# Token graph: ScalarE scales ahead of its loads, norms and weight products move into the loop, and unread products are added on TensorE

**Profiler page.** One profiled execution on the slowest core, in us unless ns is written; L12 is line 12 of the kernel. 1 busy time (PEld: TensorE's weight loads), 2 busy tenths in 40 slices (PEclk: granted clock), 3 DMA queues, 4 the chain that ended last, 5 costly groups with the idle time before them and its releaser, 6 DMA issues.

```text
span 1027.5 us, 24935 instructions
## 1 busy us (share of the span) xinstructions
PE 940.1 (91%) x8968; PEld 610.1 (59%) x8968; DVE 778.6 (76%) x2259; ACT 506.3 (49%) x916; POOL 285.0 (28%) x401
## 2 busy tenths in 40 slices
PE   2888969986999999999999999999999999958995
PEld 1878959974555555555555555555555555435663
DVE  4588846676678888888888888888888887745886
ACT  0111233332555665566556555655565556535774
POOL 3000044412023322332233222322242224242443
PEclk9976589996999999999999999999999999978998
DMA  4255400000001000100010000000000000000112
GB/s 111 72 130 128 104 2 2 1 1 22 13 13 24 14 13 13 24 14 13 13 25 13 13 14 24 14 13 14 23 15 13 14 20 16 3 2 11 51 44 63
DMA packets 52853, 29.07 MB, mean 28 GB/s; under 512 B 41954, under 2 KB 44402, under 8 KB 52738
## 3 DMA queue, kind: packets, MB, share of 16 engines
q1 hardware_dynamic: 40194, 20.82, 8.4%
q10 hardware_dynamic: 12544, 6.71, 2.6%
HBM read 13.87 MB, written 4.19 MB: 18 GB/s over the span
## 4 chain that ended last, share of the span: by engine, by line
PE 67%; DVE 5%; ACT 2%; issue 2%; POOL 0%; SPq 0%; DMA 0%; POOLq 0%; ACTq 0%; DVEq 0%
PE bank L1054 13%; PE bank L1066 12%; PE bank L1073 11%; PE bank L1042 9%; PE bank L1028 7%; PE bank L1058 3%; PE bank L1043 3%; PE bank L1010 2%; PE bank L1018 2%; DVE c_qk L1257 2%; PE bank L1364 1%; PE bank L1371 1%; DVE c_qk L1269 1%; ACT c_qk L1318 1%; PE bank L1003 1%
## 5 line engine op out<-in xcount | busy, mean ns | idle before, releaser
L950 ACT ACTIVATE c_p<-bank 128x1024 f32<-128x1024 f32 x256 | 248.2, 1021 | 252.0 <-PE bank L1058 252.0
L804 DVE TENSOR_REDUCE c_nmax<-bank 128x4 f32<-128x512 f32 (+3 forms) x512 | 226.5, 486 | 57.8 <-PE bank L1043 55.8
L744 POOL TENSOR_TENSOR c_oz<-c_oz,c_gs 128x256 f32<-128x256 f32 x128 | 78.3, 644 | 488.2 <-DVE c_gs L846 488.2
L1054 PE MATMUL bank<-c_qk 32*128 32x512 f32 x1024 | 146.9, 643 | 0.4 <-DMA c_qk<-c_nmax_t 0.4
L1042 PE MATMUL bank<-c_kbd,c_qk 128*128 128x512 bf16 (+3 forms) x512 | 139.8, 313 | 1.9 <-DVE c_nmax L804 1.6
L1066 PE MATMUL bank<-c_p,c_v 128*32 128x512 f32 x1024 | 136.4, 604 | 4.0 <-ACT c_p L950 3.9
L1073 PE MATMUL bank<-w_sel,c_om 128*128 128x84 f32 x1024 | 138.2, 278 | 0.8 <-DVE c_om L813 0.8
L1073 PEld LDWEIGHTS bank<-w_sel,c_om 128*128 128x128 f32 x1024 | 124.8, 192 | 18.1 <-DVE c_om L813 1.7
L1054 PEld LDWEIGHTS bank<-c_qk 32*128 32x128 f32 x1024 | 40.2, 183 | 107.2 <-ACT c_qk L936 50.3
L813 DVE TENSOR_TENSOR c_om<-bank,c_live 128x512 f32<-128x512 f32 x128 | 88.3, 690 | 18.6 <-PE bank L1066 12.3
L1043 PE MATMUL bank<-w_tri,w_onehot 128*128 128x128 bf16 x512 | 95.8, 219 | 0.0
(11 more groups left out here) (190 smaller groups left out, 1439.6 us busy)
## 6 DMA issues: line engine op xcount, KB each, us to landing
c_kbd<-c_qk SPq DMA_DIRECT2D x128, 64.0 KB, 2.0
a_id_rows<-in_x SPq DMA_DIRECT2D x16, 256.0 KB, 3.4
a_id_rows<-in_x ACTq DMA_DIRECT2D x16, 256.0 KB, 3.5
c_qk<-c_nmax_t SPq DMA_DIRECT2D x256, 4.0 KB
out_h<-c_qk SPq DMA_DIRECT2D x16, 256.0 KB, 2.6
a_pe_rows<-in_table ACTq DMA_DIRECT2D x64, 32.0 KB, 2.5
a_pe_rows<-in_table SPq DMA_DIRECT2D x64, 32.0 KB, 2.6
cst<-in_consts SPq DMA_DIRECT2D x1, 642.0 KB, 5.2
```

The costliest lines, as they stand in the source:

```text
L744: i = pool.tensor_tensor(o, o, w.to_broadcast([T, NE, NH, D]), ALU.mult)
L804: i = dve.tensor_reduce(nmax[:, u, b // 2, :, b % 2, a], MB[(3 * b + j) % 2][:, at:at + NH * w] .rearrange("p (n w) -> p n w", n=NH), X, A ...
L950: act.activation(P[:, b % 2, 2 * h:2 * h + 2, :].rearrange("p n c -> p (n c)"), banks[:, 2 * h * 512:(2 * h + 2) * 512], ACT.Exp).then_inc ...
L1054: pe.matmul(ps[n], K[r, q, b, :], Q[r, q, b, :], start=True, stop=False, skip_group_check=True)
```

**Starting point.**

| what | value |
|---|---|
| time, median of 3 runs | 1027.83 us (1027.1 to 1029.23) |
| profiled execution: own time, span | 1029.29 us, 1027.5 us |
| busy over the span: PE, DVE, ACT | 940.1 us, 778.6 us, 506.3 us |
| granted TensorE clock, mean | 0.944 |

**Task.**

```python
def _pos_graph(seq_inputs):
    si = seq_inputs[:, :, None]
    mask = si != 0
    equal = si == si.transpose(0, 2, 1)
    rel = equal.astype(f32) * tril * mask.astype(f32) * mask.transpose(0, 2, 1).astype(f32)
    norm = rel.sum(-2, keepdims=True)
    return rel / where(norm == 0, 1.0, norm)
...
pe = emb_table[(length - arange(T) * seq_mask) * seq_mask]          # (128, 128, 64)
nrm = jnp.sqrt(jnp.sum(pe * pe, axis=1, keepdims=True))
pe = pe / jnp.maximum(nrm, EPS)
h_n = jnp.einsum('bth,oh->bto', pe, W_in)
pe = jnp.einsum('bji,bjh->bih', A_in, h_n) + b_oah
```

**Modification.** The norms and the weight products no longer stand ahead of the loop: each engine runs them between two rounds of it, the norms ahead of the third round, the weight products ahead of later ones. The products now use PSUM banks 2 and 3, which the loop doesn't use. ScalarE scales pair `it - 2` before it issues the loads of pair `it`. In ten rounds, behind each group's gather, TensorE does two products of 64 rows by 512 columns in bf16 that nothing reads.

```diff
-def rounds_out(pairs, stages):
+def rounds_out(pairs, stages, behind=None):
     last = max(late for late, _ in stages)
     for it in range(pairs + last):
+        if behind and it - 1 in behind:
+            behind[it - 1]()
         for late, f in stages:
...
+def keep_running(pe, bank, cst, n):
+    for _ in range(n):
+        pe.matmul(bank, cst[:, 0:64].bitcast(BF16), cst[:, 0:256].bitcast(BF16), start=True, stop=True)
...
 # VectorE
-                dve.wait_ge(S["ps_placed"], 1)
-                dve.tensor_copy(placed_t[:]..., ps[2][:, 0:2 * B]).then_inc(S["placed_t"], 1)
-                dve.wait_ge(S["ps_sums"], 1)
-                dve.tensor_scalar(inv[:], ps[3][:, 0:B // 2], 1e-24, None, ALU.max).then_inc(S["sums"], 1)
                 dve.wait_ge(S["key_t"], 1)
                 dve.wait_ge(S["consts"], 16)
-                W.vector_a(dve)
-                W.vector_b(dve)
+                def norms():
+                    # the four lines taken out above
...
-                rounds_out(NG // 2, [(0, graph), (1, mean), (2, store), (3, statistics)])
+                rounds_out(NG // 2, [(0, graph), (1, mean), (2, store), (3, statistics)],
+                           {1: norms, 14: lambda: W.vector_a(dve), 16: lambda: W.vector_b(dve)})
 # ScalarE
-                rounds(act, NG // 2, [(0, lambda it, g, u, s: fetch(act, it, g, u, s, 1)), (2, turned)])
+                rounds(act, NG // 2, [(2, turned), (0, lambda it, g, u, s: fetch(act, it, g, u, s, 1))])
 # TensorE: transposes and products of the norms move into norms(), and
-                W.products_a(pe)
-                W.products_b(pe)
-                pe.wait_ge(W.S["done"], 1)
+                def weights():
+                    pe.wait_ge(S["sums"], 1)
+                    W.products_a(pe)
...
                     m.then_inc(S["ps_agg"], 1)
+                    if 3 <= it + 1 <= 12:
+                        keep_running(pe, ps[2], cst, 2)
...
-                rounds_out(NG // 2, [(2, turn), (1, gather), (2, project)])
+                rounds_out(NG // 2, [(2, turn), (1, gather), (2, project)], {1: norms, 13: weights, 15: lambda: W.products_b(pe)})
 # products_a, vector_a, products_b, vector_b: banks 4 to 7 become banks 2 and 3
```

More of the change, by code:

```diff
@@ L254, in _ @@
                     dve.scalar_tensor_tensor(y[:, n:2 * T], x[:, 0:2 * T - n], bit[:, 0, k:k + 1], y[:, n:2 * T], ALU.mult, ALU.add).then_inc(S["placed"], 1)
-                dve.wait_ge(S["ps_placed"], 1)
-                dve.tensor_copy(placed_t[:].rearrange("p c b -> p (c b)"), ps[2][:, 0:2 * B]).then_inc(S["placed_t"], 1)
-                dve.wait_ge(S["ps_sums"], 1)
-                dve.tensor_scalar(inv[:], ps[3][:, 0:B // 2], 1e-24, None, ALU.max).then_inc(S["sums"], 1)
                 dve.wait_ge(S["key_t"], 1)
                 dve.wait_ge(S["consts"], 16)
-                W.vector_a(dve)
-                W.vector_b(dve)
+                def norms():
+                    dve.wait_ge(S["ps_placed"], 1)
+                    dve.tensor_copy(placed_t[:].rearrange("p c b -> p (c b)"), ps[2][:, 0:2 * B]).then_inc(S["placed_t"], 1)
+                    dve.wait_ge(S["ps_sums"], 1)
+                    dve.tensor_scalar(inv[:], ps[3][:, 0:B // 2], 1e-24, None, ALU.max).then_inc(S["sums"], 1)
                 def graph(it, g, u, s):
@@ L333, in _ @@
                 pe.transpose(ps[1][:, 0:B], idf[:], ident).then_inc(S["ps_id"], 1)
[L334 to L349, removed]
@@ L350, in _, with norms @@
-                W.products_a(pe)
-                W.products_b(pe)
-                pe.wait_ge(W.S["done"], 1)
+                def norms():
+                    pe.wait_ge(S["sq0"], 2)
+                    pe.wait_ge(S["row"], 1)
+                    pe.wait_ge(S["placed"], 8)
+                    for c in range(2):
+                        m = pe.transpose(ps[2][:, c * B:(c + 1) * B], placed[:, 0, c * T:(c + 1) * T], ident)
+                    m.then_inc(S["ps_placed"], 1)
+                    pe.wait_ge(S["placed_t"], 1)
+                    pe.wait_ge(S["rows2"], 1)
+                    pairs = row[0:1, :].rearrange("o (p k) -> o k p", k=2)
+                    used = placed_t[:].rearrange("j c (p k) -> j c k p", k=2)
+                    for k in range(2):
+                        r = slice(k * H, (k + 1) * H)
+                        pe.matmul(ps[3][r, 0:B // 2], sq0[0:1, r], pairs[:, k, :], start=True, stop=False)
+                        pe.matmul(ps[3][r, 0:B // 2], rows2[:, 0, :], used[:, 0, k, :], start=False, stop=False)
+                        m = pe.matmul(ps[3][r, 0:B // 2], rows2[:, 1, :], used[:, 1, k, :], start=False, stop=True)
+                    m.then_inc(S["ps_sums"], 1)
@@ L421, in products_a @@
         for k in range(NH * NE):
-            pe.matmul(self.ps[4][0:D, k * D:(k + 1) * D], self.wq_o[:, k, :], self.wk_o[:, k // NE, :], start=True, stop=True)
+            pe.matmul(self.ps[2][0:D, k * D:(k + 1) * D], self.wq_o[:, k, :], self.wk_o[:, k // NE, :], start=True, stop=True)
         for k in range(2):
             r = slice(k * H, (k + 1) * H)
-            pe.matmul(self.ps[5][r, 0:H], self.w4[:, 0, :], self.w4[:, 1, :], start=True, stop=True)
-            m = pe.matmul(self.ps[5][r, H:2 * H], self.w4[:, 2, :], self.w4[:, 3, :], start=True, stop=True)
+            pe.matmul(self.ps[3][r, 0:H], self.w4[:, 0, :], self.w4[:, 1, :], start=True, stop=True)
+            m = pe.matmul(self.ps[3][r, H:2 * H], self.w4[:, 2, :], self.w4[:, 3, :], start=True, stop=True)
         m.then_inc(self.S["ps_a"], 1)
@@ L432, in vector_a @@
         dve.tensor_scalar(self.qk_d[:].rearrange("d n e c -> d (n e) c")[:, :, 0:D],
-                          self.ps[4][0:D, 0:NH * NE * D].rearrange("d (k c) -> d k c", c=D), float(D) ** 0.5, None,
+                          self.ps[2][0:D, 0:NH * NE * D].rearrange("d (k c) -> d k c", c=D), float(D) ** 0.5, None,
                           ALU.mult).then_inc(self.S["qk_d"], 1)
@@ L436, in vector_a @@
             r = slice(k * H, (k + 1) * H)
-            dve.tensor_copy(self.w_qk[r, r], self.ps[5][r, 0:H]).then_inc(self.S["built"], 1)
-            dve.tensor_copy(self.w_vo[r, r], self.ps[5][r, H:2 * H]).then_inc(self.S["built"], 1)
+            dve.tensor_copy(self.w_qk[r, r], self.ps[3][r, 0:H]).then_inc(self.S["built"], 1)
+            dve.tensor_copy(self.w_vo[r, r], self.ps[3][r, H:2 * H]).then_inc(self.S["built"], 1)
     def products_b(self, pe):
@@ L446, in products_b @@
                 rows = slice(r * H, (r + 1) * H)
-                pe.matmul(ps[6][rows, n * 128:(n + 1) * 128], hl_d[:, n, 0:H], qk_d[:, n].rearrange("d e c -> d (e c)"), start=True, stop=True)
-                pe.matmul(ps[7][rows, n * D:(n + 1) * D], hl_d[:, n, 0:H], self.wv_d[:, n, :], start=True, stop=True)
-            pe.matmul(ps[5][:, n * D:(n + 1) * D], hl_d[:, n, H:H + 128], self.wv_d[:, n, :], start=True, stop=True)
+                pe.matmul(ps[2][rows, n * 128:(n + 1) * 128], hl_d[:, n, 0:H], qk_d[:, n].rearrange("d e c -> d (e c)"), start=True, stop=True)
+                pe.matmul(ps[3][rows, n * D:(n + 1) * D], hl_d[:, n, 0:H], self.wv_d[:, n, :], start=True, stop=True)
+            pe.matmul(ps[3][:, 128 + n * D:128 + (n + 1) * D], hl_d[:, n, H:H + 128], self.wv_d[:, n, :], start=True, stop=True)
             for e in range(NE):
-                m = pe.matmul(ps[7][32 * n:32 * n + 32, H + e:H + e + 1], qk_d[:, n, e, :], hl_d[:, n, H:H + 1], start=True, stop=True)
+                m = pe.matmul(ps[3][32 * n:32 * n + 32, H + e:H + e + 1], qk_d[:, n, e, :], hl_d[:, n, H:H + 1], start=True, stop=True)
         m.then_inc(self.S["ps_b"], 1)
@@ L459, in vector_b @@
         dve.wait_ge(self.S["ps_b"], 1)
[L460 to L463, removed]
+        dve.tensor_copy(self.w_q[:].rearrange("p e (n c) -> p n e c", n=NH), ps[2].rearrange("p (n e c) -> p n e c", n=NH, e=NE))
+        dve.tensor_copy(self.w_v[:], ps[3][:, 0:H])
+        dve.tensor_copy(self.b_q[:], ps[3][:, H:H + NE])
+        dve.tensor_copy(self.b_v[:], ps[3][:, 128:128 + H]).then_inc(self.S["done"], 1)
 class LayerNorm:
```

**Estimate beforehand.** The prediction took a serial chain ahead of the loop and VectorE as nearest limit within it. It summed 14.6 - 6 - 2 - 2 - 2 + 5 to about 8 us gained: 1020 us, range 1011 to 1028.

**Effect.** Change in run time: +1.0%.

The change made the kernel slower: 1039.79 us median (1037.16 to 1040.85, 4 runs) against 1027.47 us of the kernel before (median of 4 runs), ratio 1.0105, 95% interval 1.0087 to 1.0123. The profiled execution took 1037.16 us, with a span of 1035.3 us.

What follows compares the result with a forecast made beforehand.

Steps and rivals of the forecast that it cites:

- The early start: Ahead of the loop: the first comparison starts at about 18.5 us instead of 33.12 us, 14.6 us earlier.
- VectorE's wait for ids would grow by some 2 us: In the loop: ScalarE's loads go out behind its scaling, so this 1.7 us wait grows some 2 us, mostly in first rounds.
- TensorE's wait of 11.6 us for the scaling: In the loop: this wait for ScalarE largely goes, but returns little because VectorE is the limit.
- The weight products were charged at 6 us: In the last rounds: the pipeline drains and little hides the weight products, a cost of 6 us.
- VectorE's copies: With the weight products in the last rounds: VectorE's copies cost 2 us.
- the norms in the third round: Third round: the norms stop VectorE, where it would soon wait for loads anyway, a cost of 2 us.
- The unread products and the clock: TensorE at full clock: 48 instead of 46 matmuls in 10 us, some 3 us, plus a little next stage; 5 us summed.
- the 8.5 us estimated: On TensorE: 40 unread products at about 0.21 us each, inside its idle time if the clock stays up.
- the way to a slower time: Loop: later loads and unread products lengthen each round 0.8 us, weight products fully exposed, about 1036 us; slower given 0.11.

**Why the prediction was wrong.**

The forecast was 1020 us, faster; it is 1039.79 us. The main cause is ScalarE's new order. With it the id load goes out only after a scaling which itself waits, through the transposes and the means, for the comparison of the round before. The chain closes once a round: the rounds took 7.32 us on average instead of 6.32 us. VectorE's wait for the ids rose from 1.7 us to 25.2 us. With the order of the kernel before put back and everything else of the change kept, the kernel took 1026.33 us, and the wait was 0.9 us. With the order alone put into the kernel before, it took 1044.17 us against 1028.58 us. With everything of the change kept and only the id load moved back ahead of the scaling, it took 1023.11 us.

Point by point:

- The early start, forecast at 14.6 us, was right: the first comparison moved from 33.12 to 17.88 us, 15.2 us.
- The step that failed is the sentence that VectorE's wait for ids would grow by some 2 us, mostly in the first rounds. It grew by 23.5 us, in nearly every round (13 waits). So small a growth is that of a load which only starts somewhat later. It would hold if the scaling depended on work of two rounds earlier, as the load itself does: it waits only for the gather of two pairs before. The forecast followed no dependency of the scaling itself. VectorE runs its list in order: the means that feed the scaling stand behind the comparison of the round just begun. So the scaling, and with it the load of the next pair, cannot come earlier than that comparison. The load, 3.3 us from its issue until VectorE goes on, lies in the chain, and VectorE stands idle for about 2 us of it each time. From the first to the last pair the loop took 106.50 us instead of 90.31 us, and 93.35 us with the order put back: 13.2 of the 16.2 us are the order's.
- TensorE's wait of 11.6 us for the scaling was said to return little. It went to 0.3 us, and in the kernel after, the longer rounds hide what that was worth. With the id load alone moved ahead of the scaling it also stayed at 0.3 us, against 17.0 us with the whole order put back, and the kernel was 3.2 us faster (1023.11 against 1026.33 us). In the two profiles the loop to the last pair was no shorter for it (94.22 and 93.35 us), but the stretch from the last pair to the next stage was (18.22 and 23.35 us): there the second half of the weight products started 0.1 us instead of 2.8 us after the last pair's comparison, and took 4.9 us instead of 7.3 us. With the order put back, TensorE had waited 1.99 us for a scaling just ahead of them. So "little" is right for the loop; how much of the 3.2 us is this wait's and how much TensorE's speed in that one execution is not shown.
- The weight products were charged at 6 us in the last rounds, VectorE's copies at 2 us and the norms in the third round at 2 us, 10 us in all. With the order put back, the loop to the last pair took 3.0 us longer than in the kernel before (93.35 against 90.31 us) and the stretch from there to the next stage 10.1 us longer (23.35 against 13.28 us). That is 13.1 us, which leaves 2.2 us of that kernel's 15.3 us lead, as its median says (1026.33 against 1028.58 us). The mechanism was right and its size some 3 us short. The norms held VectorE for 2.8 us (23.64 to 26.40 us); what is left, 10.3 us, is put down to the weight products and the copies. In the kernel after, that stretch took 9.3 us more (22.58 us). Moved to the middle of the loop, with the order put back and no unread products, they let the kernel take 1024.06 us against 1026.64 us, and the stretch was down to 13.46 us.
- The unread products and the clock were to return 5 us, of which the forecast's rows gave 3 us; no return can be seen. With the old order the kernel took 1026.33 us with them (ratio 0.9974 to the kernel before on its chip) and 1026.64 us without (0.9977); with the new order 1039.79 us (1.0105) and 1039.21 us (1.0102). The gather did get faster: between 30 and 105 us one of its instructions took 328 ns on average with them and 411 ns without (new order). But TensorE is not what a round waits for. They also cost more of its time than the 8.5 us estimated: 14.4 us for the 35 of 40 that the trace has, none under 379 ns where 0.21 us was assumed. By the trace each writes 128 rows by 512 columns, not 64 by 512.

The sum that came, from the two profiled executions: -15.2 us at the start, +16.2 us in the loop, +9.3 us at its end, and -2.5 us in the stages behind, which was not followed, is +7.8 us of span, 1027.5 to 1035.3 us. The medians differ by more, 12.3 us: the profiled execution after the change was the fastest of four (1037.16 us), and the one before it took 1029.29 us against a median of 1027.47 us. The forecast had named later loads and unread products together as the way to a slower time, 0.8 us a round and 1036 us in all. The id load was that way, by itself, at 1.0 us a round.

The Trainium skill says in "DMA: Bandwidth & Descriptors", section "Rules for kernel authors": "Issue the DMA early, do compute, wait on its semaphore late". The runs agree: with the id load alone issued ahead of the scaling again, the kernel took 1023.11 us instead of 1039.79 us.

**What to carry to other kernels.**

Before an issue of a load is moved behind a computation in an engine's list, follow the dependencies of that computation around the whole loop, with the in-order list of each engine as one of the edges, and count in how many rounds the chain closes: a chain that closes in one round and is longer than any engine's own work in it sets the round's length, here 7.3 us instead of 6.3 us, however idle the engines look. An engine's wait that delays nothing in the loop (here 11.6 us of TensorE for ScalarE) is not worth a later load; if the scaling is to go ahead, only the loads that are not waited for may go behind it. Work moved from ahead of a pipeline to its end is still in the open; in the middle of the loop a part of it is hidden (6.2 us paid there for 9.9 us at the end).

**What the runs showed of the hardware.**

The granted clock of a window does not always tell how fast TensorE was. In the change without its unread products, one window and one gather in it:

```profile
60.00:80.00 20.00, 17.59 (x77) 15.51 (x77) 16.23 (x78) 3.75 (x12) 0.00 (x0) 1.00 0.36 98
```

```profile
69.98 3.52 PE L373 MATMUL bank<-a_pe_rows,a_rel 128*128 128x65 f32 x16
```

The 16 instructions of a pair's gather took 3.52 us at a granted clock that reads 1.00 (2.4 GHz). In the kernel after they took as long inside a window that reads 0.50 (1.2 GHz), while earlier eight of them took 1.00 us:

```profile
110.00:120.00 10.00, 9.33 (x77) 8.66 (x75) 7.09 (x32) 1.14 (x4) 0.00 (x0) 0.50 0.44 109
```

```profile
40.72 1.00 PE L373 MATMUL bank<-a_pe_rows,a_rel 128*128 128x65 f32 x8
...
113.97 3.52 PE L373 MATMUL bank<-a_pe_rows,a_rel 128*128 128x65 f32 x16
```

So the durations of one and the same instruction were the better witness. The Trainium skill warns of this in "TensorE: Matmul & The Clock Gate", section "Seeing it yourself": clock events in a trn2 trace have been "observed to be unreliable"; this run agrees.
